# Router logits with the weights stationary and the batch streaming, and row gathers three tiles ahead, in a mixture-of-experts layer

## What was changed

The logits of a batch were computed in eight products of 8 columns, each with a 128x128 piece of the batch as the stationary operand and the router's weights moving. Now the router's weights, padded to 32 columns, are stationary, and the 512 tokens of a batch stream past them, in two products for a batch; four batches fill the 128 partitions of a PSUM bank, with experts on partitions. ScalarE copies such a bank to SBUF (`copy_logits`), and four transposes bring the tokens back to partitions (`logits_of_tokens`). The selection's two parts are four batches each, and read the logits in another layout. The idle matmuls between the logits are gone. In the tiles, gathers run three ahead throughout, with four buffers instead of five, and some steps of VectorE and TensorE in the tile loop change places.

```diff
 NJ = N // P
-BP = 5
+BP = 4
+EP = 32
 PARTS = ((0, BP * JB), (BP * JB, NJ))
...
 NSLOT = 8
-NHG = 5
-
-LEAD4 = 10
+NHG = 4
 NQ = UNIT // CHUNK
...
         sums = wlo32[:, T0 + 9 * NBLK:T0 + 10 * NBLK]
+        lgT = [wlo32[:, T0 + 10 * NBLK + i * T:T0 + 10 * NBLK + (i + 1) * T] for i in range(2)]
 
...
 
-        bk_warm = (banks[6], banks[0], banks[1])
+        bk_warm = (banks[6], banks[0])
         bk_cnt = banks[1]
...
 
-        def ahead(t):
-
-            if t < LEAD4:
-                return range(t + 3, t + 4)
-            return range(t + 3 if t == LEAD4 else t + 4, min(t + 5, TILES))
-
         def store_gates(engine, b):
...
                     scatter(t - 2)
-                for u in ahead(t):
-                    gather(u)
+                if t + 3 < TILES:
+                    gather(t + 3)
             gp.wait_ge(s_sc, 16 * TILES)
...
 
+            def copy_logits(part):
+                act.wait_ge(s_lgt, BP * (part + 1))
+                S(lgT[part], bk_log[part][:, 0:T], ACT.Copy).then_inc(s_lgs, 1)
+
             def router_exp(part, j0, j1):
...
             modulate(4)
+            copy_logits(0)
             modulate(5)
...
             router_exp(0, *PARTS[0])
+            copy_logits(1)
             for b in range(4, 6):
...
 
-            def logits(b, half):
-                if half == 0:
-                    pe.wait_ge(s_h2, 2 * b + 2)
-                for j in range(2 * half, 2 * half + 2):
-                    for k in range(KD):
-                        at = (b * JB + j) * E
-                        ins = MM(bk_log[b // BP][:, at:at + E], hT[b][:, k * T + j * P:k * T + (j + 1) * P], rw[:, k * E:(k + 1) * E],
-                                 start=(k == 0), stop=(k == KD - 1))
+            def logits(b):
+
+
+                pe.wait_ge(s_h2, 2 * b + 2 if b < BP else max(2 * b + 2, 12))
+                i = b % BP
+                for k in range(KD):
+                    ins = MM(bk_log[b // BP][EP * i:EP * i + EP, 0:T], rw[:, k * EP:(k + 1) * EP], hT[b][:, k * T:(k + 1) * T],
+                             start=(k == 0), stop=(k == KD - 1), tile_position=(0, EP * i))
+                ins.then_inc(s_lgt, 1)
+
+            def logits_of_tokens(part):
+                pe.wait_ge(s_lgs, part + 1)
+                for j in range(JB):
+                    ins = nc.tensor.transpose(bk_log[part][:, j * P:(j + 1) * P], lgT[part][:, j * P:(j + 1) * P], ident)
                 ins.then_inc(s_log, 1)
...
             transposes(3, 1)
-            logits(0, 0)
+            logits(0)
             transposes(4, 0)
-            logits(0, 1)
             back(0, 0)
-            logits(1, 0)
+            logits(1)
             back(0, 1)
-            logits(1, 1)
             transposes(4, 1)
             transposes(5, 0)
             back(1, 0)
             transposes(5, 1)
-            logits(2, 0)
+            logits(2)
             back(1, 1)
-            logits(2, 1)
             transposes(6, 0)
-            logits(3, 0)
+            logits(3)
             transposes(6, 1)
             back(2, 0)
-            logits(3, 1)
             transposes(7, 0)
             transposes(7, 1)
-            logits(4, 0)
             back(2, 1)
-            logits(4, 1)
+            logits_of_tokens(0)
+            logits(4)
             back(3, 0)
-            logits(5, 0)
-
-            warm(3, 2)
+            logits(5)
             back(3, 1)
-            logits(5, 1)
-            warm(5, 2)
-            logits(6, 0)
-            warm(5, 2)
-            logits(6, 1)
-            warm(5, 2)
-            logits(7, 0)
+            logits(6)
+            logits(7)
             back(4, 0)
-            logits(7, 1)
+            logits_of_tokens(1)
             back(4, 1)
...
                     tile_transpose(t + 1)
-                for u in ahead(t)[0:1]:
-                    slot_table(u, u % 2)
+                if 2 <= t < TILES - 3:
+                    slot_table(t + 3, (t + 3) % 2)
                 products(1, tile(t), e0, tile(t - 1), e1)
-                for u in ahead(t)[1:2]:
-                    slot_table(u, u % 2)
+                if t < 2:
+                    slot_table(t + 3, (t + 3) % 2)
             products(0, None, 0, TILES - 1, es[TILES % 8 + 1])
...
 
-                ve.wait_ge(s_log, j1 // JB * 2)
+                ve.wait_ge(s_log, part + 1)
                 desc_b = desc.unsqueeze(1).broadcast_to([P, n, E])
-                lg3 = bk_log[part][:, j0 * E:j1 * E].rearrange("p (j e) -> p j e", e=E)
+                lg4 = bk_log[part][:, 0:T].rearrange("p (j b e) -> p b j e", b=BP, e=EP)[:, :, :, 0:E]
                 d1_, d2_, oh1_ = (a[:, j0 * E:j1 * E] for a in (d1, d2, oh1))
                 d13, d23, oh13, tm3 = (a[:, j0 * E:j1 * E].rearrange("p (j e) -> p j e", e=E) for a in (d1, d2, oh1, tm))
-                link(V.tensor_reduce(m8[:, 0, j0:j1], lg3, AX_X, ALU.max))
-                V.tensor_tensor(d13, lg3, over(0), ALU.subtract).then_inc(s_d, 1)
+                m04 = m8[:, 0, j0:j1].rearrange("p (b j) -> p b j", b=BP)
+                link(V.tensor_reduce(m04, lg4, AX_X, ALU.max))
+                V.tensor_tensor(d1_.rearrange("p (b j e) -> p b j e", b=BP, e=E), lg4, m04.unsqueeze(3).broadcast_to([P, BP, JB, E]),
+                                ALU.subtract).then_inc(s_d, 1)
                 ve.wait_ge(s_d, part + 1)
...
                     es = expert_numbers(ve, etile[0:1, t:t + 6])
-                par, other, to = t % 2, 1 - t % 2, ahead(t)
-                tokens = len(to) > 0
+                par, other = t % 2, 1 - t % 2
+
+                tokens = 2 <= t < TILES - 3
                 gate(t, es[2 + t % 4])
                 if t >= 2:
                     bias_y(t - 2, par, es[t % 4])
                 split_hi(t, par, 0)
                 if tokens:
-                    tokens_compare(to[0])
+                    tokens_compare(t + 3)
                 if t + 1 < TILES:
                     tile_lo(t + 1, other)
-                if t >= 1 and tokens and to[0] + 1 < TILES:
-                    slot_steps(to[0] + 1, (to[0] + 1) % 2)
+                if t < 2:
+
+                    for i in chunks_of(t):
+                        w_lo(i)
+                elif t + 4 < TILES:
+                    slot_steps(t + 4, par)
                 split_lo(par, 0, at + 1)
                 n = 1
                 if tokens:
-                    tokens_count(to[0] % 2, at + 3)
+                    tokens_count(other, at + 3)
                     n = 4
-                if t < 2:
-
-                    for i in chunks_of(t):
-                        w_lo(i)
                 split_hi(t, par, 1)
                 if tokens:
-                    tokens_place(to[0] % 2, at + 4)
+                    tokens_place(other, at + 4)
                 split_lo(par, 1, at + n + 1)
                 if tokens:
-                    tokens_index(to[0], to[0] % 2, at + 6)
+                    tokens_index(t + 3, other, at + 6)
                 at += 6 if tokens else 2
                 if t >= 2:
                     for i in chunks_of(t):
                         w_lo(i)
-                for u in to[1:2]:
-                    at = lookup(u, at)
-                    slot_steps(u + 1, (u + 1) % 2)
-                if t == 0:
+                else:
+                    at = lookup(t + 3, at)
+                    if t == 1:
+                        slot_steps(5, 1)
+                if t == 2:
                     rank_starts()
```

More of the change, by code:

```diff
@@ L47 @@
 P_RW = P_SW2 + 2 * D
-P_SUBJ = P_RW + KD * E
+P_SUBJ = P_RW + KD * EP
 P_END = P_SUBJ + SE
@@ L168, in moe_kernel @@
         sw2 = par_[0:SH // 2, P_SW2:P_SW2 + 2 * D]
-        rw = par_[:, P_RW:P_RW + KD * E]
+        rw = par_[:, P_RW:P_RW + KD * EP]
         subj = par_[0:NSUBJ, P_SUBJ:P_SUBJ + SE]
@@ L182, in moe_kernel @@
                                          sem("modulation_ready"), sem("h_modulated"))
+        s_lgt, s_lgs = sem("logits_by_expert"), sem("logits_by_expert_copied")
         s_back, s_log, s_hrow, s_hst = sem("h_rows_transposed"), sem("logits_done"), sem("h_rows_copied"), sem("h_rows_stored")
@@ L1216, in parameters @@
     for k in range(KD):
-        put(P_RW + k * E, a["router_w"][k * P:(k + 1) * P])
+        put(P_RW + k * EP, a["router_w"][k * P:(k + 1) * P])
     return p
```

## The program it belongs to

```python
B, T, D, E, FF, TOPK = 8, 512, 256, 8, 1024, 2          # x is (8, 512, 256) float32
h = layer_norm(x) * ln_g + ln_b                          # over D
h = (h - h.mean(1)) * rsqrt(h.var(1) + 1e-08)            # over the 512 tokens of a batch
h = h * gamma[:, None, :] + beta[:, None, :]             # from the batch's subject
h_flat = h.reshape(-1, D)
probs = softmax(h_flat @ router_w)                       # logits: 4096 tokens x 8 experts
gates, idx = top_k(probs, 2);  gates = gates / gates.sum(-1)
hid = relu(einsum('nd,edf->nef', h_flat, exp_w1) + exp_b1)
eout = einsum('nef,efd->ned', hid, exp_w2) + exp_b2
y = einsum('ned,ne->nd', eout, combine)                  # combine: the two gates of each token
return x + y
```

## The kernel as it stood

| what | value |
|---|---|
| median of 3 executions | 516.13 us (515.57 to 517.37) |
| the profiled execution's own time | 517.13 us |
| its span in the trace | 515.3 us |
| TensorE busy | 479.5 us (93%) |
| VectorE busy | 394.2 us (76%) |
| ScalarE busy | 277.3 us (54%) |
| GpSimd busy | 258.6 us (50%) |
| mean granted TensorE clock | 0.935 of full |

### One profiled run, no edit

How to read it: one execution, slowest core, us unless ns; L and a number is a source line. 1 busy time by engine, 2 the same in 40 slices (tenths; PEclk the granted TensorE clock), 3 DMA queues, 4 the chain that set the end, 5 groups by cost and what they waited for, 6 DMA issues and landing times.

```text
span 515.3 us, 16220 instructions
## 1 busy us (share of the span) xinstructions
PE 479.5 (93%) x5818; PEld 444.2 (86%) x5818; DVE 394.2 (76%) x1431; ACT 277.3 (54%) x836; POOL 258.6 (50%) x331
## 2 busy tenths in 40 slices
PE   7888996799989999999999999999999999999990
PEld 4688983699978999999999999899999989999990
DVE  4876348889887888888888888888888887777550
ACT  2554432566654656665666566556665655454540
POOL 0632113156654655565556565656565655455532
PEclk8776567999998999999999999999999999999996
DMA  8941246544443434444444444344434332323221
GB/s 314 391 165 42 82 146 149 162 91 104 95 87 77 99 85 94 92 109 87 92 105 94 87 93 108 92 87 91 110 89 92 68 54 44 51 46 54 33 32 21
DMA packets 37822, 51.71 MB, mean 100 GB/s; under 512 B 8064, under 2 KB 29840, under 8 KB 37488
## 3 DMA queue, kind: packets, MB, share of 16 engines
q0 software_dynamic: 13632, 18.91, 21.8%
q1 hardware_dynamic: 22016, 31.17, 19.0%
q10 hardware_dynamic: 2096, 0.60, 0.4%
HBM read 36.74 MB, written 18.11 MB: 106 GB/s over the span
## 4 chain that ended last, share of the span: by engine, by line
PE 87%; DVE 5%; DMA 3%; issue 1%; ACT 1%; POOL 1%; DVEq 0%; SPq 0%; ACTq 0%; POOLq 0%
PE bank L696 37%; PE bank L703 36%; PE bank L529 3%; PE bank L651 3%; PE bank L540 2%; PE bank L511 2%; PE bank L645 2%; PE bank L520 1%; DMA par<-in_params 1%; DMA out_rows<-yout,tok 1%; DVE tns L794 1%; DMA hg<-h_rows,tok 1%; DVE wlo L1033 0%; DVE hidlo L1048 0%; POOL whi L291 0%
## 5 line engine op out<-in xcount | busy, mean ns | idle before, releaser
L466 ACT ACTIVATE hid<-bank,par 128x128 f32<-128x128 f32 x568 | 162.5, 369 | 169.5 <-PE bank L696 169.3
L696 PE MATMUL bank<-hThi,whi 128*128 128x128 f16 x1136 | 188.3, 219 | 5.2 <-DVE wlo L1033 1.7
L696 PE MATMUL bank<-hTlo,whi 128*128 128x128 f16 x1136 | 188.2, 219 | 0.0
L696 PE MATMUL bank<-hThi,wlo 128*128 128x128 f16 x1136 | 156.4, 219 | 0.0
L703 PE MATMUL bank<-whi,hidlo 128*128 (+1 forms) x568 | 155.1, 273 | 0.0
L703 PE MATMUL bank<-whi,hidhi 128*128 (+1 forms) x568 | 155.1, 273 | 0.0
L703 PE MATMUL bank<-wlo,hidhi 128*128 (+1 forms) x568 | 155.1, 273 | 0.0
L342 POOL DMA_INDIRECT out_rows<-yout,tok x71 | 115.6, 1628 | 34.0 <-issue 33.2
L326 POOL TENSOR_TENSOR held_gp<-zero 1x1 f32<-1x1 f32 x142 | 50.5, 356 | 148.0 <-DVE tok L1024 94.1
L696 PEld LDWEIGHTS bank<-hThi,whi 128*128 (+1 forms) x1136 | 111.0, 98 | 15.3 <-issue 7.9
L1043 DVE CAST hidhi<-hid 128x512 f16<-128x512 f32 x142 | 71.4, 503 | 60.1 <-ACT hid L466 59.9
(11 more groups left out here) (163 smaller groups left out, 536.1 us busy)
## 6 DMA issues: line engine op xcount, KB each, us to landing
stage<-in_exp_w SPq DMA_DIRECT2D x64, 256.0 KB
whi<-in_x SPq DMA_DIRECT2D x8, 512.0 KB, 8.8
out_rows<-in_x SPq DMA_DIRECT2D x8, 512.0 KB, 16.3
h_rows<-wlo SPq DMA_DIRECT2D x8, 512.0 KB, 3.8
hg<-h_rows,tok POOLq DMA_INDIRECT x71, 3.3
out_rows<-yout,tok POOLq DMA_INDIRECT x71
b2row<-in_exp_b SPq DMA_DIRECT2D x1, 1024.0 KB, 20.7
par<-in_params SPq DMA_DIRECT2D x1, 493.5 KB, 6.5
```

The source lines that it names most:

```text
L466: ins = S(hid32[:, par, c * P:(c + 1) * P], bk_hid[half][:, (c - 4 * half) * P:(c - 4 * half + 1) * P], ACT.Relu, bias=vcol[:, bass.ds(e * ...
L696: hid_ins = MM(o, lhs[w, k], h[:, par, k * P:(k + 1) * P], start=(n == 0), stop=(n == 3 * KD - 1))
```

## Timing with the edit

Run time went down by 4.2%.

The changed kernel takes 494.85 us (median of 4 executions, 494.70 to 495.76) against 516.75 us for the kernel before in the same session: a ratio of 0.9581, 95% interval 0.9556 to 0.9606, or 20.4 to 22.9 us less. The profiled execution has a span of 493.7 us and a mean granted clock of 0.968.

The account below looks back on a forecast made before the run. TensorE at half clock was taken to bound the first stage; 29 us of work and some 3 us of waits after 27.8 us end near 60 instead of 74.4 us, saving 14 us: 502.5 us, range 498 to 511.

Parts of the forecast that it names:

- The direction and the mechanism of the logits: First stage, logits to count: TensorE at half clock bounds it, dense 512-column streams keep the clock full; faster 0.87.
- The size of that half: First stage from 27.8 us: 29 us of TensorE work, some 3 us of waits, end near 60 us; saving 14 us.
- A batch's logits: First stage: two streamed products per batch cost about 4 x 0.49 = 2.0 us, all eight batches 16 us, at full clock.
- The second selection is over before TensorE: End of first stage: the 4.3 us selection starts near 54 us, ends before TensorE; the count follows the last rows turned back.
- gathering three instead of four tiles ahead should cost nothing while TensorE bounds the tiles: Experts' tiles: the shorter gather lead was claimed to cost nothing while TensorE bounds them.
- The strongest counter-case: First stage: streams 32 of 128 columns wide leave half clock, logits take 30 us, kernel 525 us; slower had chance 0.09.

## Review

### Why the prediction was wrong

The main cause of the outcome is TensorE's clock in the first stage, from the normalisations to the choice of experts: by the traces, 16.7 of the 21.6 us by which the span got shorter lie ahead of the first expert product. With logits products of 8 moving columns (the columns of the operand that streams past the one held in TensorE) the granted clock was 0.50 from 50 to 70 us while TensorE was busy in all of that time; with streams of 512 columns it is 1.00 from 30 to 60 us, and the count of the selections, which everything behind it waits for, stands at 57.8 us instead of 74.3 us. That it is the clock, and neither the orientation of the products nor the missing idle matmuls, was shown by widening the old products: with 128 moving columns instead of 8, and the order, the held operand and the idle matmuls as before, the clock was 1.00 from 30 to 60 us too, the count stood at 57.4 us, and the kernel took 502.04 us against 516.73 us. Taking away only the 18 idle matmuls gave 512.44 us and left the clock at 0.50.

- **The direction and the mechanism of the logits were right.** The prediction said that the stretch was bound by TensorE at half clock and that dense streams would keep the clock full. With the streamed logits alone, and the old gathers and tile loop put back, the kernel took 501.12 us, 15.6 us less.
- **The size of that half was put a little too low.** It was 14 us in the prediction, with 29 us of work and 3 us of waits from 27.8 us on, and TensorE done near 60 us; its last rows turned back ended at 57.4 us. From the first stream at 28.4 us to there TensorE was busy for 27.1 us and idle for 1.9 us. A batch's logits were put at 2.0 us, from four groups of transposes of 0.49 us, and took 1.83 us. In TensorE's own work at full clock the new logits save nothing: the old products took 2 x 0.79 = 1.58 us for a batch there.
- **"The second selection is over before TensorE" was wrong, at small cost.** It ends at 57.67 us, 0.25 us behind the last rows turned back, and releases the count. The shorter TensorE work has brought VectorE's chain to the front.
- **The step that failed is "gathering three instead of four tiles ahead should cost nothing while TensorE bounds the tiles".** The tiles' half of the change was priced at zero, and it gains: the tiles' half of the change alone (gathers three ahead, four buffers, the steps that change places, with the old logits) took 511.26 us, 5.5 us less (4.1 to 7.0). The prediction asked only what a shorter lead could cost, and that was indeed nothing: in the traces TensorE waited 0.8 us for gathered rows after the change and 1.1 us before it. What the prediction left out is what the step from three to four had cost: in tile 10 two lookups of tokens follow each other, TensorE waits 2.42 us for VectorE between them, and runs some 3 us at half clock behind the wait, together about 4.0 us of lost pace in that trace. With the second lookup alone taken away the tiles took 422.3 us instead of 426.2 us in the trace, and the measured time of the kernel fell by 1.8 to 4.0 us, by the medians 2.2 us. The rest of the 5.5 us is not shown by a run of its own; a second wait for a lookup, 1.5 us in the first tiles, is gone where their steps change places. The wait in tile 10 stood in the trace of before, as the longest of TensorE's in the tiles.
- **The strongest counter-case did not come.** The prediction priced it at 525 us, for streams that fill 32 of 128 columns of the array and leave the clock at half. The clock was 1.00 from 30 to 60 us.

The Trainium skill, in "TensorE: Matmul & The Clock Gate", Part 1, says of this clock: "the default state is throttled, and activity releases the throttle." The two levels that it gives, 1.2 and 2.4 GHz, agree with the 0.50 and 1.00 of the windows here. What the windows add is that a TensorE which the profile calls busy for 10.00 of 10 us can be at the lower one.

### What to carry to other kernels

Where the granted clock is 0.50 although TensorE is busy without a gap, look at the shape of the products: here products of 8 moving columns ran at 0.50, and widening them to 128 columns, most of them unused data, brought 1.00 and was worth about as much as turning the product round (502.04 and 501.12 us). Price every stage's products and transposes again at the other clock, since all of them speed up together, not only those that were changed: four transposes took 0.85 to 0.95 us at 0.50 and 0.44 to 0.49 us at 1.00. And read the longest waits of the bound engine over the whole kernel before calling a part of a change free: a single stop of 2.4 us in one of 71 tiles cost TensorE some 4 us of pace in the trace, and the kernel without it was 1.8 to 4.0 us faster.

### What the runs showed of the hardware

In the kernel before, TensorE ran at half clock without a gap in its work: 51 TensorE instructions in ten microseconds, all of it busy, at 0.50. At full clock, float32 products of 128 moving columns cost hardly more than those of 8: 0.89 us for eight records against 0.79 us. And in this trace a short stop cost more than itself: the windows of the kernel before in tile 10, one microsecond each, show the clock falling at the end of the stop of 2.42 us, and 0.50 from 155 to 158 us with TensorE at work again:

```profile
154.00:155.00 1.00, 0.00 (x0) 0.00 (x0) 1.00 (x6) 0.00 (x0) 0.00 (x0) 0.91 0.69 60
155.00:156.00 1.00, 0.85 (x8) 0.67 (x9) 0.99 (x5) 0.00 (x0) 0.77 (x2) 0.50 0.46 71
156.00:157.00 1.00, 1.00 (x9) 0.80 (x8) 0.91 (x6) 0.00 (x0) 0.89 (x2) 0.50 0.18 14
157.00:158.00 1.00, 1.00 (x9) 0.81 (x7) 0.40 (x3) 0.00 (x0) 0.85 (x2) 0.50 0.87 259
158.00:159.00 1.00, 1.00 (x15) 0.95 (x13) 0.00 (x0) 0.00 (x0) 0.23 (x1) 0.88 0.44 149
```
